# A transformer block on 8 cores: f16 matmuls in place of f32 transposes in the MLP, and its output bias on VectorE

## What was changed

The normalized tokens of quarters 1 to 3 stay in f32; ScalarE copies their high f16 part at tile 2, right behind that tile's GELU, VectorE subtracts to get the low part at tile 3, and TensorE turns both with f16 matmuls against the f16 identity, accumulated in PSUM, 24 in place of 12 f32 transposes for each quarter. The bias matmuls go (two for each of the eight tiles of tokens, 16 in all), with the rows they read, their fills and their two loads. The bias is loaded to all partitions, multiplied once by the gate at tile 6 of quarter 0, and added to the eight residual tiles by VectorE at tile 14 of each quarter.

```diff
+GATE_BIAS_AT, BIAS_AT = 6, 14
...
+        gate_bias = att[:, 0, :]
+        xn2_parts = att[:, 1:3, :].rearrange("p s d -> p (s d)").bitcast(F16).rearrange("p (k u d) -> p k u d", k=2, u=TQ)
...
-        pick = sb("pick", [P, P], F16)
-        bias_rows = sb("bias_rows", [P, D], F16)
...
-                    for (at, n, _), (dst, row) in zip(BIASES, ((wq_l[:, KF, :], REM), (wp_l[:, KF, :], REM), (bias_rows, 0))):
+                    for (at, n, _), (dst, row) in zip(BIASES, ((wq_l[:, KF, :], REM), (wp_l[:, KF, :], REM))):
...
+            sp.wait_ge(att_mm, NQ * KC)
+            sp.dma_start(gate_bias, fc2_b.rearrange("(a n) -> a n", a=1).broadcast_to([P, D])).then_inc(f2_in, 16)
...
-            constant(pool.memset(bias_rows[:, :], 0.0))
...
-            constant(pool.memset(pick[:, :], 0.0))
-            constant(pool.memset(pick[0:2, :], 1.0))
...
@@ scalar: MLP loop, behind the GELU of tile m
+                    if c + 1 < NQ and m == NORM_AT:
+
+                        act.wait_ge(ln2_norm, c + 2)
+                        if c:
+                            act.wait_ge(ln2_mm, KC * (c + 1))
+                        else:
+                            act.wait_ge(att_mm, NQ * KC)
+                        act.activation(xn2_parts[:, 0], xn2[:, (c + 1) % 2], ACT.Copy).then_inc(parts_high, 1)
...
@@ vector: MLP loop, tile m
-                        dve.wait_ge(g_used, M - 2)
+                        used = M - 3
+                        if used % MF == MF - 1:
+                            dve.wait_ge(fc2_mm, TQ * (used // MF + 1))
+                        else:
+                            dve.wait_ge(g_used, used + 1 - used // MF)
...
+                    if c + 1 < NQ and m == NORM_AT + 1:
+
+                        dve.wait_ge(ln2_norm, c + 2)
+                        dve.wait_ge(parts_high, c + 1)
+                        dve.tensor_tensor(xn2_parts[:, 1], xn2[:, (c + 1) % 2], xn2_parts[:, 0], ALU.subtract).then_inc(parts_low, 1)
+                    if c == 0 and m == GATE_BIAS_AT:
+
+                        dve.wait_ge(f2_in, 16)
+                        dve.scalar_tensor_tensor(out=gate_bias, in0=gate_bias, scalar=WSCALE, in1=gates[:, 1, :], op0=ALU.mult,
+                                                 op1=ALU.mult).then_inc(gate_bias_set, 1)
+                    if m == BIAS_AT:
+
+                        dve.wait_ge(ln2_norm, c + 1)
+                        dve.wait_ge(gate_bias_set, 1)
+                        for t in range(TQ * c, TQ * (c + 1)):
+                            dve.tensor_tensor(tok[:, t, :], tok[:, t, :], gate_bias, ALU.add).then_inc(bias_added, 1)
...
+                    dve.wait_ge(bias_added, t + 1)
                     dve.tensor_tensor(tok[:, t, :], tok[:, t, :], gated[:, u, :], ALU.add).then_inc(x2_done, 1)
...
+            def turn_parts(bank, k, done):
+
+                columns = [(slice(k * P, (k + 1) * P), P)] if k < KF else [(slice(D - P, D), P), (slice(KF * P, D), REM)]
+                for u in range(TQ):
+                    for cols, rows in columns:
+                        for i in range(2):
+                            last = pe.matmul(ps[0:rows, bank, u * P:(u + 1) * P], xn2_parts[:, i, u, cols], ident_h[:, :], start=(i == 0), stop=(i == 1))
+                last.then_inc(done, 1)
...
-                        pe.wait_ge(ln2_norm, c + 2)
+                        pe.wait_ge(parts_low, c + 1)
                         pe.wait_ge(ln2_low, j)
-                        turn([xn2[:, (c + 1) % 2, u] for u in range(TQ)], BANK_T, s - TURNS_AT, ln2_mm)
+                        turn_parts(BANK_T, s - TURNS_AT, ln2_mm)
...
-                                                     start=(m == 0 and i == 0), stop=False)
-                            if u == TQ - 1:
+                                                     start=(m == 0 and i == 0), stop=(m == MF - 1 and i == 2))
+                            if u == TQ - 1 and m < MF - 1:
                                 last.then_inc(g_used, 1)
                             if m == MF - 1:
-
-                                for k in range(2):
-                                    last = pe.matmul(ps[:, 2 * u + k, 0:HALF], pick[:, :], bias_rows[:, k * HALF:(k + 1) * HALF], start=False, stop=True)
                                 last.then_inc(fc2_mm, 1)
```

More of the change, by code:

```diff
@@ L147, in block_kernel @@
     BP = 96
-    IDENTITY_SET, BIAS_ROWS_CLEAR, CONSTANTS = 6, 9, 19
+    IDENTITY_SET, BIAS_ROWS_CLEAR, CONSTANTS = 6, 8, 16
     ROW_BANK = 2
@@ L229, in block_kernel @@
         ident_h = sb("ident_h", [P, P], F16)
+        gate_bias = att[:, 0, :]
+        xn2_parts = att[:, 1:3, :].rearrange("p s d -> p (s d)").bitcast(F16).rearrange("p (k u d) -> p k u d", k=2, u=TQ)
         ones = att[:, 0, 0:P]
-        BN = 5 * D // BP
+        BN = 4 * D // BP
         bias_f = gates[0:BP, 0, 0:BN]
         bias_h, bias_l = (gates[0:BP, 1, at:at + BN // 2].bitcast(F16) for at in (0, BN // 2))
-        pick = sb("pick", [P, P], F16)
-        bias_rows = sb("bias_rows", [P, D], F16)
         minus_half = sb("minus_half", [P, 2], F32)
@@ L270, in block_kernel @@
             sem(n) for n in ("t_mm", "probs_high", "probs_low", "o_mm", "inv_done", "out_done"))
+        f2_in, gate_bias_set, bias_added, parts_high, parts_low = (
+            sem(n) for n in ("f2_in", "gate_bias_set", "bias_added", "parts_high", "parts_low"))
         p_mm, p_gated, x1_done = sem("p_mm"), sem("p_gated"), sem("x1_done")
@@ L411, in block_kernel @@
         G_COLUMNS = 2 * (D - G_MAIN)
-        BIASES = ((0, 3 * D, qkv_b), (3 * D, D, proj_b), (4 * D, D, fc2_b))
+        BIASES = ((0, 3 * D, qkv_b), (3 * D, D, proj_b))
         block = ctx.enter_context(nc.Block())
@@ L580, in _ @@
             constant(pool.memset(wp_l[REM:P, KF, :], 0.0))
-            constant(pool.memset(bias_rows[:, :], 0.0))
-            pool.wait_ge(bias_loaded, 64)
+            pool.wait_ge(bias_loaded, 48)
             pool.tensor_scalar(bias_f, bias_f, WSCALE, None, ALU.mult).then_inc(bias_split, 1)
@@ L1062, in _ @@
             pe.wait_ge(consts_set, IDENTITY_SET)
-            pe.wait_ge(bias_loaded, 64)
+            pe.wait_ge(bias_loaded, 48)
             pe.transpose(ps[:, 1, 0:MF], f_rows, ident[0:MF, 0:MF]).then_inc(f_turned, 1)
@@ L1089, in _ @@
                         pe.wait_ge(wq_low, KC)
-                        pe.wait_ge(bias_in, 16 * 6)
+                        pe.wait_ge(bias_in, 16 * 4)
                         pe.wait_ge(consts_set, CONSTANTS)
```

## The program it belongs to

```python
# D = 576, 16 heads of 36, MLP = 2304, T = 1024 tokens on each core
ada = silu(c) @ ada_w + ada_b
shift_msa, scale_msa, gate_msa, shift_mlp, scale_mlp, gate_mlp = split(ada, 6)
x = x + gate_msa * attention(modulate(layernorm(x), shift_msa, scale_msa), qkv_w, qkv_b, proj_w, proj_b)
h = gelu(modulate(layernorm(x), shift_mlp, scale_mlp) @ fc1_w + fc1_b)
x = x + gate_mlp * (h @ fc2_w + fc2_b)
```

## The kernel as it stood

| | us |
|---|---|
| median of 3 runs | 514.81 (511.27 to 516.1) |
| the profiled execution's time | 512.95 |
| its span on the slowest core | 511.4 (cores: 502.7 to 511.4) |
| granted TensorE clock, mean of a core | 0.936 to 0.959 |

### Its profile

How to read it: one execution, slowest core, us unless ns; L and a number is a source line. 1 busy time by engine, 2 the same in 40 slices (tenths; PEclk the granted TensorE clock), 3 DMA queues, 4 the chain that set the end, 5 groups by cost and what they waited for, 6 DMA issues and landing times.

```text
span 511.4 us, 11342 instructions; the slowest of 8 cores (502.7 to 511.4 us)
## 1 busy us (share of the span) xinstructions
PE 447.9 (88%) x3883; PEld 366.1 (72%) x3883; DVE 265.1 (52%) x576; ACT 183.1 (36%) x454; POOL 102.3 (20%) x87
## 2 busy tenths in 40 slices
PE   3648384989799969999898999999999999999995
PEld 0137263768588758888677888888888888888884
DVE  0484386757676554558968755444422542242223
ACT  1163243437766454567553323112211221111110
POOL 4310027020698940012650000000000000000000
PEclk9969787979799959999999999999999999999999
DMA  7999778442857736223410020010000100010001
GB/s 169 259 229 208 171 180 181 97 107 61 196 140 164 229 74 160 68 54 99 136 49 1 7 89 0 3 47 1 1 1 2 47 1 1 3 47 0 1 1 48
DMA packets 32735, 42.64 MB, mean 83 GB/s; under 512 B 4826, under 2 KB 23779, under 8 KB 32550
## 3 DMA queue, kind: packets, MB, share of 16 engines
q1 hardware_dynamic: 31254, 36.58, 29.4%
q0 software_dynamic: 1424, 5.33, 4.0%
HBM read 29.82 MB, written 2.36 MB: 63 GB/s over the span
## 4 chain that ended last, share of the span: by engine, by line
PE 64%; DMA 9%; SPq 9%; DVE 7%; issue 7%; ACT 4%; DVEq 0%; ACTq 0%
PE ps L1210 20%; PE ps L1238 20%; PE ps L1099 9%; DMA big<-qkv_out 6%; PE ps L1132 4%; SPq L477 4%; PE ps L1182 3%; DMA big<-L_cond_qkv_w 3%; PE ps L1023 2%; SPq L461 2%; PE ps L1148 1%; SPq L381 1%; ACT probs_h L741 1%; DVE qkv_out L868 1%; PE ps L1139 1%
## 5 line engine op out<-in xcount | busy, mean ns | idle before, releaser
L1238 PE MATMUL ps<-big 128*128 128x288 f16 x864 | 117.0, 286 | 0.2 <-DVE big L973 0.2
L1238 PEld LDWEIGHTS ps<-big 128*128 128x128 f16 x864 | 84.4, 98 | 19.9 <-issue 0.5
L764 ACT ACTIVATE big<-ps,f_bias 128x256 f32<-128x256 f32 x72 | 34.1, 474 | 170.2 <-PE ps L1210 163.8
L1099 PE MATMUL ps<-xh,big 128*128 128x256 f16 (+1 forms) x504 | 71.0, 291 | 17.4 <-DVE qkv_out L868 13.3
L971 DVE CAST big<-big 128x256 f16<-128x256 f32 x72 | 21.1, 293 | 114.7 <-ACT big L764 114.5
L1099 PEld LDWEIGHTS ps<-xh,big 128*128 128x128 f16 (+1 forms) x504 | 51.1, 104 | 28.1 <-issue 20.4
L1210 PE MATMUL ps<-xh,w_l 128*128 128x256 f16 x360 | 51.1, 273 | 0.0
L1210 PE MATMUL ps<-xh,w_h 128*128 128x256 f16 x360 | 51.1, 273 | 0.0
L1210 PE MATMUL ps<-xl,w_h 128*128 128x256 f16 x288 | 43.2, 273 | 0.0
L868 DVE SCALAR_TENSOR_TENSOR qkv_out<-ps,qkv_out 128x256 f16<-128x256 f32 (+1 forms) x56 | 23.2, 417 | 37.2 <-ACT qkv_out L714 37.1
L714 ACT ACTIVATE qkv_out<-ps 128x256 f16<-128x256 f32 (+1 forms) x56 | 21.8, 388 | 53.3 <-DMA big<-qkv_out 43.8
(11 more groups left out here) (151 smaller groups left out, 682.4 us busy)
## 6 DMA issues: line engine op xcount, KB each, us to landing
big<-qkv_out SPq DMA_DIRECT2D x128, 64.0 KB
tok<-L_cond_fc_w POOLq DMA_DIRECT2D x9, 576.0 KB, 5.5
w_l<-L_cond_ada_w SPq DMA_DIRECT2D x8, 576.0 KB, 10.0
stage_gates<-L_cond_fc_w SPq DMA_DIRECT2D x6, 576.0 KB, 4.7
big<-L_cond_qkv_w SPq DMA_DIRECT2D x4, 448.0 KB, 12.6
tok<-x SPq DMA_DIRECT2D x8, 216.0 KB, 13.8
out<-tok SPq DMA_DIRECT2D x3, 576.0 KB, 2.8
big<-L_cond_qkv_w SPq DMA_DIRECT2D x4, 416.0 KB, 14.7
```

The source lines that it names most:

```text
L764: act.activation(gelu[:, m % 3, :], ps[:, fc1_bank(m), 0:QT], ACT.Gelu, bias=f_bias[:, m:m + 1], scale=1 / WSCALE).then_inc(gelu_done, 1)
L1099: last = pe.matmul(ps[0:m, bank, 0:QT], wa[:, b * P:b * P + m], xa[:, quarter(a)], start=(i == 0), stop=(i == PASSES - 1))
L1238: last = pe.matmul(ps[:, 2 * u + k, 0:HALF], ga[:, m % 3, u * P:(u + 1) * P], wa[:, m, k * HALF:(k + 1) * HALF], start=(m == 0 and i == 0) ...
```

## A guess before measuring

TensorE was taken to bound the two-layer MLP at the end. New waits of 5.9 us, less 1.95 for bias matmuls and 0.5 for the start, gave +3.5 us: 518.0 us predicted, range 513.0 to 522.5.

## Timing with the edit

Run time went up by 1.5%.

| | before | after |
|---|---|---|
| median of all runs, us | 514.1 (6 runs, 511.27 to 516.1) | 521.24 (6 runs, 518.11 to 524.53) |
| ratio, 95% interval | | 1.0146 (1.0097 to 1.0195) |
| span of the profiled execution, cores | 502.7 to 511.4 | 508.8 to 522.9 |
| core 1: first MLP matmul, us from the start | 283.0 | 286.4 |
| core 1: from that matmul to the end | 228.4 | 236.5 |

A forecast was written before the change was run, and what follows sets the result against it.

The forecast's parts named there:

- The likeliest case: Whole kernel: within 1% of the time before, at 0.66; slower by over 1% 0.28, faster by over 1% 0.06.
- The net loss: Whole kernel: 5.9 us of new waits less 1.95 and 0.5 us of gains, +3.5 us.
- the sum: New waits 5.9 us, less 1.95 for bias matmuls and 0.5 for the kernel's start: +3.5 us.
- The wait in quarter 0: First turn of quarter 1's tokens, in quarter 0: starts at about 298.7 instead of 294.85, 3.8 us later.
- The waits in quarters 1 and 2: First turn there comes at about 351.7 against 350.65 in quarter 1: 1.05 us, and as much in quarter 2.
- The 16 bias matmuls: Removed from TensorE in the MLP: 288 columns, 0.122 us each, 1.95 us gained for all sixteen.
- a drop of the granted clock behind the new pause would cost more than the sum says: TensorE behind the new pause: a lower clock would add to the loss; no size given.
- The turns themselves gain nothing: TensorE's turns: two f32 transposes cost 0.110 us each, two f16 matmuls of 128 columns 0.108 us.
- The scaled bias fits into VectorE's idle time: MLP: VectorE, 52% busy, takes the scaled bias and 8 residual additions of 0.76 us in its idle time.
- The start of the kernel: Two small loads and two fills fewer at the start may give up to 1 us; 0.5 in the sum.
- The only pause: TensorE in quarter 0 pauses only 0.73 us, quarter 1's first turn waiting for VectorE's normalization.

The follow-up runs named there:

- the bias half alone: Output bias added on VectorE, turns by f32 transposes as before, against the kernel before: 511.15 us (10 runs), ratio 0.9969 (0.994 to 0.9998).
- the turns' half alone: Two f16 parts turned by f16 matmuls, output bias still on TensorE, against the kernel before: ratio 1.0205 (1.0164 to 1.0245; 3 runs).

## Afterwards

### Why the prediction came out as it did

The main cause of the loss is a new wait of TensorE. The kernel's last stage, the MLP, is bound by TensorE, and the change put a ScalarE copy and a VectorE subtraction, which make the high and low f16 parts, between the normalization of a quarter and its first turn (the transposition of a chunk of its features). TensorE came to that turn before the parts were ready: it waited 4.66 us in quarter 0 where it had waited 0.73 us, and 0.80 us in quarters 1 and 2 where it had not waited. With the turns begun two steps later and every added instruction kept, the kernel took 1.0006 (0.9983 to 1.0028) of the time before, against 1.0146 (1.0097 to 1.0195) with the change as it is. The times of the stage below run from the first MLP matmul to the end, on core 1, in one profiled execution of each kernel: 228.4 us before, 236.5 us after.

The forecast was 518.0 us, 513.0 to 522.5, slower for a new wait. The direction and the main cause were right, and 521.24 us lies in the range. The likeliest case was put at 66% for within 1% and 28% for slower by more; it was slower by 1.5%. The net loss was forecast at 3.5 us (which from the 514.81 us of then gives 518.3, not 518.0) and was 7.1 us. For the MLP stage alone the sum says 5.9 - 1.95 = 4.0 us where 8.1 were measured, and what it left out makes up all but 0.1 us of the difference: 2.37 us for the clock, 1.34 us for the last chunk and 0.25 us for the scaled bias. That the time lies in the range is owed to the range's width, not to the sum.

- The wait in quarter 0, forecast to grow by 3.8 us from a series of single durations, grew by 3.93 us. From normalization to turn every step of the series lay within 0.1 us of its forecast, though the forecast allowed 0.1 us from the low part to the turn here and 0.25 us in the other quarters, and it was 0.25 us here too.
- The waits in quarters 1 and 2, forecast at 1.05 us each, moved the work behind them by 0.97 us each.
- The 16 bias matmuls, forecast at 1.95 us, gave 1.95 us. With only the bias moved to VectorE and the turns left as before, the stage went from 228.4 to 226.7 us and the kernel took 0.9969 (0.994 to 0.9998) of the time.
- **The step that failed: the sum had no term for the clock.** It was named in one sentence ("a drop of the granted clock behind the new pause would cost more than the sum says") and priced at nothing. With the 4.66 us pause the granted clock fell to 0.50 on every core, and on core 1 the work behind it took 2.37 us longer. With 40 matmuls in the pause whose result nobody reads, the clock stayed at 1.00 and the stage went from 236.5 to 233.8 us. "TensorE: Matmul & The Clock Gate" of the Trainium skill says in its section "HAM oscillation — how this bites in real kernels" that waits between bursts of matmuls bring the clock down, so that the next burst starts slow; the trace with the 4.66 us pause agrees.
- "The turns themselves gain nothing" took 0.108 us for a pair of f16 matmuls everywhere. It held for the four chunks of 128 features, 0.22 us for the turn of a chunk's two tiles before and after. The last chunk, where weights of 128 and 64 columns alternate, took 0.88 us in place of 0.43 us: 1.34 us in three quarters, which the sum left out. With the same eight matmuls grouped by width the turn took 0.66 us.
- "The scaled bias fits into VectorE's idle time" was wrong by 0.25 us: it stands ahead of a chunk's low part, for which the next turn waits. The additions to the residual did fit.
- The start of the kernel was forecast to give up to 1 us for two loads and two fills fewer (three fills go, and one load comes in later). This gain is not shown. The whole change made the mean span of the cores 6.8 us longer and the MLP stage 8.1 us, and the bias half alone made them 2.2 and 1.7 us shorter, which leaves 0.5 to 1.3 us for what stands ahead of the MLP. But the turns' half alone, which keeps all those loads and fills, made them 8.9 and 9.3 us longer, and leaves some 0.5 us too.
- "The only pause" in quarter 0 was 0.73 us: the trace of before has another of 0.22 us, at 287.97 us, ahead of the first matmul of the second layer. It stays after the change (0.23 us) and changes nothing.

### What to carry to other kernels

Before anything is put between a producer and the engine that bounds the kernel, write down the series of durations to the moment at which that engine comes by, in program order of every engine on the way: here it was right to 0.1 us. It has to hold every wait on the way: when the copy was moved behind the next GELU, the wait of quarter 1 was forecast to vanish, and 0.49 us stayed, because that GELU itself waits for TensorE. A long wait found in this way on TensorE is priced twice, with its own length and with what the matmuls behind it lose at the lower clock, here another 2.4 us for 4.66. If the work can be asked for later, as here by one constant, both go; here two other waits, 1.2 us together, came in their place, and the kernel ended level with the one before. The half worth keeping was the bias on VectorE alone, at 0.9969 (0.994 to 0.9998) of the time.

### What the runs showed of the hardware

- Whether the lower clock set in went with the length of the pause, in one profiled execution of each kernel: with 4.66 us on all eight cores, with 3.50 us (the copy moved behind GELU 3) on three of eight, where it cost 1.5 to 1.7 us, and not at all with the 0.73 us of before or where matmuls filled the pause.
- f16 matmuls of 128 moving columns, each with its own weights, start 0.055 us apart while the weights keep 128 columns. At each change between 128 and 64 columns the next start comes 0.15 us later. Grouped by width, eight took 0.66 us; alternating, 0.88 us. The f32 transposes of before alternate in the same way at an even 0.11 us. "TensorE: Matmul & The Clock Gate", section "Weight-path perf modes — Fast Weight Load (FWL) and DoubleRow", of the Trainium skill says that the fast load of weights applies to 128 weight columns that are not f32. That would put each of those changes between a fast and an ordinary load, and leave the f32 transposes without any; that this is the reason no run here shows.
- An f32 transpose of 128x128 cost 0.11 us of TensorE's time, as much as the two f16 matmuls that replace it.
